# Four graph layers on one core: the first layer's value products split into float32r, and some work of the last layer moved by one step

## The diff under test

In the first layer the probabilities and the values are split into a high and a low float32r part, and the product of four tiles is made from three float32r products (high by high, high by low, low by high). ScalarE evicts the transposed tile to a two-deep buffer `P32`; GpSimd makes the high part with a copy (for the eighth tile of a batch ScalarE does) and the low part with a subtraction; VectorE makes the low part of the values. The negation of the row maximum moves from GpSimd to ScalarE. The masking no longer has a buffer of its own. Evictions, row scaling and normalization of a batch come one or more steps later. Half of the adjacency casts move one batch on, four tiles of the transposed adjacency are kept in bfloat16 and widened by GpSimd after the layer, and the second layer's first products are put between the last value products. In the last layer the eviction of pairs, the scaling of rows, the copies of the transposed `x` and the refinement of the normalization come one step later.

```diff
+                    if k.cur and r >= 6 or k.prev and r <= 5:
+                        u = (r - 6) % NT
+                        quad, part = u // 4, u % 4
+                        bb, q = (b, p) if r >= 6 else (b - 1, 1 - p)
+                        if part == 0:
+                            pe.wait_ge(A["split_ok"], bb * NT + 4 * quad + 4)
...
+                        high, low = hsplit[q][:, 0], hsplit[q][:, 1]
+                        for m in (2 * part, 2 * part + 1):
+                            ph, pl = PS[quad][0][:, m, :], PS[quad][1][:, m, :]
+                            nc.tensor.matmul(psO[:], high[:, m, :], ph, start=(m == 0), stop=False)
+                            nc.tensor.matmul(psO[:], high[:, m, :], pl, start=False, stop=False)
+                            mm = nc.tensor.matmul(psO[:], low[:, m, :], ph, start=False, stop=(m == NT - 1))
...
-                        for m in (2 * j, 2 * j + 1):
-                            mm = nc.tensor.matmul(psO[:], hN[:, q, m, 0:C], PT[:, hq, m, :],
-                                                  start=(m == 0), stop=(m == NT - 1))
...
+                        if k.prev or r >= 3:
+                            act.wait_ge(A["split_ok"], s - 2)
...
+                            if t in HIGH_ON_ACT:
+                                nc.scalar.copy(PS[t // HT][0][:, ms, cols_n], v4(psT[half][:]))
+                            nc.scalar.copy(P32[:, t % 2, ms, :], v4(psT[half][:])).then_inc(A["pt_done"], 1)
                     if k.cur:
                         i = p * NT + r
+                        act.wait_ge(A["w_done"], b * NT + r + 1)
+                        alone(act)
+                        nc.scalar.activation(negmax[:, i:i + 1], rowmax[:, i:i + 1], ACT.Copy,
+                                             scale=-1.0).then_inc(A["nm_ok"], 1)
                         act.wait_ge(A["nm_ok"], b * NT + r + 1)
-                        nc.scalar.activation(T[:, r % 4, :], T[:, r % 4, :], ACT.Exp, bias=negmax[:, i:i + 1],
+                        nc.scalar.activation(T0[:, r % 4, :], T0[:, r % 4, :], ACT.Exp, bias=negmax[:, i:i + 1],
                                              accum_out=sums[:, i:i + 1]).then_inc(A["exp_done"], 1)
...
+                nc.vector.scalar_tensor_tensor(hsplit[q][:, 1, ts, :], v4(psB[:]), 1.0 / DOWN,
+                                               hsplit[q][:, 0, ts, :].bitcast(F32), ALU.mult,
+                                               ALU.subtract).then_inc(A["hn_ok"], 1)
...
+            def split(k, r):
+
+                high, low = (PS[r // HT][part][:, :, r % HT * P:(r % HT + 1) * P] for part in range(2))
+                full = P32[:, r % 2]
...
+                if r not in HIGH_ON_ACT:
+                    nc.gpsimd.tensor_scalar(high, full, 1.0, 0.0, ALU.mult, ALU.add).then_inc(A["high_ok"], 1)
+                    pool.wait_ge(A["high_ok"], k.b * (NT - len(HIGH_ON_ACT)) + r + 1 - sum(t < r for t in HIGH_ON_ACT))
                     alone(pool)
...
+                nc.gpsimd.tensor_tensor(low, full, high.bitcast(F32), ALU.subtract).then_inc(A["split_ok"], 1)
...
+            l0(end, range(2))
+            pe.wait_ge(alo_ok, 1)
+            pe.wait_ge(tri_ok, HT)
+            neighbours(0, range(HT, NT), HT, HT - 1)
+            l0(end, range(2, 7))
+            pe.wait_ge(w1_ok, 2)
+            pe.wait_ge(tri_ok, NT)
+            neighbours(0, range(HT), HT, HT - 1)
...
+                    if k.cur and r in (5, 7):
+                        pair(b, (r - 5) // 2, k.index)
+                    if k.prev and r in (1, 3):
+                        pair(b - 1, 2 + r // 2, k.index)
+                    if k.prev and r in (2, 6):
+                        ln_exp(b * 2 - 2 + r // 6, r // 6)
...
-                    if k.prev and r == 0:
-                        pair(b - 1, 2, k.index)
-                    if k.prev and r == 2:
-                        pair(b - 1, 3, k.index)
-                    if k.nxt and r == 0:
+                    if k.prev and r in (0, 4) and k.index != B:
+                        rows(b - 1, r // 4)
+                    if k.nxt and r == 1:
                         x_turned(b * 2 + 4, 1)
...
-                    if k.cur and r in (4, 6):
-                        pair(b, r // 2 - 2, k.index)
```

More of the change, by code:

```diff
@@ L52, in later_batches, with middle_batches, deep_batches @@
         body(Batch(b, b // 2, b % 2, count))
+def middle_batches(eng, count, body):
+    body(Batch(1, 0, 1, count))
+    with eng.Fori(0, (count - 4) // 2) as i:
+        body(Batch(i * 2 + 2, i + 1, 0, count))
+        body(Batch(i * 2 + 3, i + 1, 1, count))
+    for b in range(count - 2, count):
+        body(Batch(b, b // 2, b % 2, count))
 def after(eng, count, body):
     body(Batch(count, count // 2, 0, count))
+def deep_batches(eng, count, body):
+    before(eng, count, body)
+    for b in range(2):
+        body(Batch(b, 0, b, count))
+    with eng.Fori(0, (count - 4) // 2) as i:
+        body(Batch(i * 2 + 2, i + 1, 0, count))
+        body(Batch(i * 2 + 3, i + 1, 1, count))
+    for b in range(count - 2, count):
+        body(Batch(b, b // 2, b % 2, count))
 def for_batches(eng, count, body):
@@ L82, in graph_layers @@
         AT = sb("AT", [P, NT, N], F32R)
+        PH = sb("PH", [P, NT, HN], F32R)
         agHL = sb("agHL", [P, 2, N], F32R)
         G = sb("G", [P, NT, N], BF16)
+        with nc.sbuf_tensor("at01", [P, 2, N], BF16) as at01:
+            pass
         dinvb = sb("dinvb", [P, N])
@@ L282, in scores, with h_back, back @@
                 mm.then_inc(A["scores_done"], 1)
-            def body(k):
+            def h_back(half):
+                for t in range(half * HT, half * HT + HT):
+                    mm = nc.tensor.transpose(psB[:, t % HT * P:(t % HT + 1) * P], hT32[:, t * P:(t + 1) * P], ident[:])
+                mm.then_inc(A["hn_ps"], 1)
+            def back(b, h):
+                pe.wait_ge(A["ot_done"], b * 2 + h + 1)
+                for t in range(HT):
+                    tr = nc.tensor.transpose(psB[:, t * P:(t + 1) * P], OT0[:, h, t * P:(t + 1) * P], ident[:])
+                tr.then_inc(A["back_done"], 1)
@@ L285, in body @@
+            def body(k, steps=range(NT)):
                 b, p = k.b, k.p
-                for r in range(NT):
+                for r in steps:
                     s = b * NT + r
-                    if k.index == B and r == 1:
+                    if k.index == B and r == 0:
                         pe.wait_ge(dinv_ok, 1)
+                        pe.wait_ge(A["w_done"], B * NT)
                         for t in range(NT):
-                            tr = nc.tensor.transpose(psS[0][:, t * P:(t + 1) * P],
+                            tr = nc.tensor.transpose(psS[1][:, t * P:(t + 1) * P],
@@ L335, in body @@
[L335 to L343, removed]
+                    if k.prev and r == 3:
+                        if k.nxt:
@@ L344, in body @@
                             pe.wait_ge(h32_ok, b * 2 + 4)
                         else:
[L346 to L350, removed]
+                            pe.wait_ge(A["y0_ok"], b * 2 - 2)
+                        back(b - 1, 0)
@@ L351, in body @@
+                    if k.prev and r == 6:
+                        if k.nxt:
+                            pe.wait_ge(A["hn_ok"], b * 2 + 4)
+                        else:
+                            pe.wait_ge(A["y0_ok"], b * 2 - 1)
+                        back(b - 1, 1)
                     if not k.nxt:
                         continue
-                    if r in (3, 4):
+                    if r in (0, 1):
                         if k.index == -1:
                             pe.wait_ge(w0_ok, 2)
[L356 to L360, removed]
+                        if r == 0:
+                            pe.wait_ge(A["x_in"][0], b * 16 + 32)
+                            if k.cur:
@@ L367, in body @@
                         pe.wait_ge(h32_ok, b * 2 + 4)
-                        if r == 7:
+                        if r == 5:
                             pe.wait_ge(A["hn_ok"], b * 2 + 3)
                         elif k.prev:
[L371 to L374, removed]
@@ L409, in ln_exp, with norm @@
                                      scale=-0.5).then_inc(A["lnexp_done"], 1)
-            def body(k):
+            def norm(b, h):
+                act.wait_ge(A["newt_done"], b * 2 + h + 1)
+                alone(act)
+                for t in range(HT):
+                    n = nc.scalar.activation(xrow(b, h * HT + t), Y0[:, h, t, :], ACT.Identity,
+                                             bias=nbias[:, h, t:t + 1], scale=rstd[:, h, t:t + 1])
+                n.then_inc(A["norm_done"], 1)
@@ new lines, in adjt_tile, with g_tile @@
+            def adjt_tile(t):
+                act.wait_ge(at_in[t // 2], 16)
+                nc.scalar.activation(at_short[t] if t < HT else AT[:, t, :], X[:, t].rearrange("p t c -> p (t c)"),
```

(149 more changed lines are left out.)

284 lines of the change are left out of this document (143 added, 141 removed).

## The computation

```python
# first layer
h = einsum('bnc,cd->bnd', x, W) + b_lin
scores = einsum('bnd,bmd->bnm', h, h) * graph
scores = where(scores == 0.0, -1e16, scores)
out = einsum('bnm,bmd->bnd', softmax(scores, axis=2), h) + b
x = layernorm(x + out)
# last layer
Wh = einsum('bnf,fo->bno', x, W)
e = leaky_relu(s1[:, :, None] + s2[:, None, :])      # s1 = Wh @ a1, s2 = Wh @ a2
e = where(adj == 0, -inf, e)
x = layernorm(x + einsum('bij,bjo->bio', softmax(e), Wh))
```

## The kernel as it stood

| what | value |
|---|---|
| median of three runs | 821.6 us (821.5 to 822.63) |
| the profiled execution, its span | 821.34 us, 819.6 us |
| PE busy, over the span | 761.0 us (93%) |
| DVE busy | 616.0 us (75%) |
| ACT busy | 566.1 us (69%) |
| POOL busy | 242.7 us (30%) |
| granted TensorE clock, mean | 0.978 |

### Profiler output for the unedited kernel

How to read it: one execution, slowest core, us unless ns; L and a number is a source line. 1 busy time by engine, 2 the same in 40 slices (tenths; PEclk the granted TensorE clock), 3 DMA queues, 4 the chain that set the end, 5 groups by cost and what they waited for, 6 DMA issues and landing times.

```text
span 819.6 us, 13258 instructions
## 1 busy us (share of the span) xinstructions
PE 761.0 (93%) x3654; PEld 562.4 (69%) x3654; DVE 616.0 (75%) x1585; ACT 566.1 (69%) x1229; POOL 242.7 (30%) x299
## 2 busy tenths in 40 slices
PE   5899999999999999999988899999599999999985
PEld 3666766766666658887446577568478778878774
DVE  2667777778777866777678977635789898898994
ACT  6877686777778675666836923821598888888873
POOL 0110000000000000000114542553357868686752
PEclk7899999999999999999998999999899999999998
DMA  8432010110000000000000000010000111010001
GB/s 296 201 104 76 2 52 0 51 51 26 0 0 0 1 0 1 0 0 1 1 1 0 1 2 0 26 52 0 2 26 18 48 39 51 13 52 14 27 14 38
DMA packets 22973, 26.43 MB, mean 32 GB/s; under 512 B 1168, under 2 KB 18832, under 8 KB 22928
## 3 DMA queue, kind: packets, MB, share of 16 engines
q1 hardware_dynamic: 22928, 25.90, 9.3%
HBM read 17.50 MB, written 4.19 MB: 26 GB/s over the span
## 4 chain that ended last, share of the span: by engine, by line
PE 34%; DVE 12%; ACT 7%; issue 6%; POOL 3%; ACTq 0%; DVEq 0%; POOLq 0%
PE psS L1104 7%; PE psO L670 6%; PE psS L1189 6%; PE psT L603 3%; PE psS L1135 3%; ACT H L1297 2%; DVE arena L790 2%; DVE arena L797 2%; PE psS L622 2%; PE psB L587 1%; ACT arena L1299 1%; POOL arena L1041 1%; PE psT L1114 1%; POOL arena L1001 1%; POOL spare L1059 1%
## 5 line engine op out<-in xcount | busy, mean ns | idle before, releaser
L330 PE MATMUL psO<-arena 128*128 128x512 f32 x256 | 120.2, 593 | 0.0
L670 PE MATMUL psO<-arena 128*128 128x256 f32 x496 | 117.3, 379 | 0.0
L437 ACT COPY arena<-psT 128x512 f32<-128x512 f32 x128 | 68.9, 591 | 60.4 <-PE psT L314 60.4
L670 PEld LDWEIGHTS psO<-arena 128*128 128x128 f32 x496 | 89.9, 190 | 12.5 <-issue 2.9
L508 DVE SCALAR_TENSOR_TENSOR arena<-psS,G 128x1024 f32<-128x1024 f32 x64 | 77.8, 1216 | 23.3 <-PE psS L281 22.5
L797 DVE CUSTOM_DVE_ANT_0 arena<-arena,G 128x1024 f32<-128x1024 f32 x64 | 92.6, 1447 | 0.0
L694 ACT ACTIVATE arena<-arena,negmax 128x1024 f32<-128x1024 f32 x64 | 74.4, 1162 | 25.9 <-DVE negmax L797 25.5
L967 POOL TENSOR_SCALAR negmax<-rowmax 128x1 f32<-128x1 f32 x64 | 12.3, 193 | 263.2 <-DVE rowmax L514 263.2
L514 DVE CUSTOM_DVE_ANT_0 arena<-psS,arena 128x1024 f32<-128x1024 f32 x64 | 78.4, 1225 | 11.2 <-DVE arena L508 8.7
L603 PE MATMUL psT<-ident,arena 128*128 128x128 f32 x512 | 67.7, 275 | 13.6 <-ACT arena L747 12.3
L603 PEld LDWEIGHTS psT<-ident,arena 128*128 128x128 f32 x512 | 57.9, 141 | 27.6 <-issue 11.3
(11 more groups left out here) (190 smaller groups left out, 1509.3 us busy)
## 6 DMA issues: line engine op xcount, KB each, us to landing
arena<-xt_dram SPq DMA_DIRECT2D x8, 512.0 KB, 4.0
X<-adj_dram SPq DMA_DIRECT2D x4, 1024.0 KB, 10.4
X<-adjt_dram SPq DMA_DIRECT2D x4, 1024.0 KB, 12.3
X<-x_dram SPq DMA_DIRECT2D x8, 512.0 KB, 4.2
arena<-X SPq DMA_DIRECT2D x8, 512.0 KB, 2.9
out_dram<-arena SPq DMA_DIRECT2D x16, 256.0 KB, 2.3
wl2S<-wl_dram SPq DMA_DIRECT2D x1, 192.0 KB, 9.0
w1tS<-w1t_dram SPq DMA_DIRECT2D x1, 128.0 KB, 10.7
```

Of the source, the lines that this page charges most:

```text
L330: mm = nc.tensor.matmul(psO[:], hN[:, q, m, 0:C], PT[:, hq, m, :], start=(m == 0), stop=(m == NT - 1))
L437: nc.scalar.copy(PT[:, hq, half * HT:(half + 1) * HT, j * P:(j + 1) * P], v4(psT[half][:])).then_inc(A["pt_done"], 1)
L670: mm = nc.tensor.matmul(o, hN[:, q, m, 0:C], PT[:, pair // 2, m, pair % 2 * 2 * P:(pair % 2 + 1) * 2 * P], start=(m == 0), stop=(m == NT - 1))
```

## A guess before measuring

The prediction took TensorE to set the first layer's pace, with all four engines at 90% and more after the change; tiles -12, layer's end -2, start +1 and last layer -3 gave 821.6 - 16 = 805.6 us, predicted 805, range 792 to 819.

## Timing with the edit

Slower: a run takes 0.88% more time than it did.

The changed kernel took 828.98 us (median of four runs, 827.69 to 830.14) against 821.55 us before: a ratio of 1.0088, 95% interval 1.007 to 1.0105. Faster was forecast, and it is slower by 7 us.

A forecast was written before the change was run, and what follows sets the result against it.

The forecast's parts named there:

- VectorE's load: First layer: VectorE has 31 us of work in TensorE's 40 us and gains the values' low halves, for which no time was given.
- the tiles: First layer: with all four engines at 90% and more, 4.25 us a tile, a gain of 64 x 0.19 = 12 us.
- TensorE's saving: First layer: products per row tile go from 1.72 to 1.44 us, saving 18 to 22 us over 64 tiles if TensorE stays limit.
- The way to slower: First layer: GpSimd's split, slowed by VectorE's SBUF use, takes 4.7 us a tile; 17 us longer, 834 in all; slower: chance 0.17.
- the second bound: First layer: ScalarE, with negation, wait of about 0.4 us and eviction pairs, reaches 35.6 us per nine tiles against TensorE's 37.
- The end of the layer: First layer's end: neighbours' products fill waits, about -2 us.
- The last layer: Last layer: later eviction of pairs gives back about a third of TensorE's 9.2 us of eviction waits in six batches, -3 us.
- The start: First layer's start: adjacency casts move into later batches, about +1 us.

## Review

### Why the prediction was wrong

**The main cause.** The kernel is 7 us slower because the first layer's part costs some 18 us and the last layer's part gives back 11. In the first layer GpSimd's new splitting and VectorE's operations with two inputs in SBUF do not run together: an operation of VectorE that begins during GpSimd's stands until GpSimd's ends. VectorE's subtraction for the next batch took 2.15 us in the mean in place of 0.75, and from 50 to 265 us each one that began during GpSimd's subtraction ended 0.54 to 0.56 us behind it. With GpSimd splitting only an eighth of each tile the kernel took 808.8 us, a ratio of 0.9856 to the kernel before, against 829.0 us and 1.0088 with the full split; with one input of VectorE's subtraction in PSUM, and GpSimd's work whole, it took 819.8 us. So the waits at this one subtraction are worth 7 of the 19 us that the full split costs. In the profiled executions the kernel with the full split and that with an eighth of it differ by 20 us: some 10 lie ahead of the eighth batch, 6 in it and 4 behind it.

**The step that failed is VectorE's load.** The prediction took VectorE's 31 us of 40, named the low halves of the values without a price (two operations of 0.69 us per batch), and counted no waits on GpSimd. In fact the next batch's subtraction rose from 0.75 to 2.15 us, twice a batch, and the first small operation of the normalization's refinement from 0.16 to 0.84, twice a batch: 2 x 1.39 + 2 x 0.68 = 4.1 us a batch, more than the 2 to 3 us that TensorE was to save. VectorE came to 36.8 us of 40 in the mean from 80 to 240 us, and TensorE waited behind it. For the first layer -13 us was forecast (-12 for the tiles, -2 at the end, +1 at the start) and 18 more were measured: some 13 of the 31 us between them lie in the first seven batches, the others in the eighth batch and at the layer's end.

**TensorE's saving was right, and was used up.** Three float32r products for one float32 product of two passes were to save 18 to 22 us over 64 tiles, or 2.2 to 2.8 a batch. TensorE's busy time fell from 40.0 to 37.7 us of 40, which is some 2 us a batch, but a batch took 35.5 us against 35.3. The forecast was 4.25 us a tile, 34.0 a batch. With VectorE's subtraction freed from GpSimd a batch took 34.0 us, and with the split cut 33.7. That it fits so well is in part luck: 4.25 was set between 4.1 and 4.44 and not added up from rows. The kernel's time does not follow it either: with the split cut to an eighth it took 808.8 us, as with the last layer's part alone (808.4). The eighth batch then begins 4.4 us earlier than there (255.2 us for 259.6), but takes 33.7 us against 29.1. What lengthens the eighth batch, beside GpSimd, was not isolated.

**The way to slower was named with the roles exchanged.** The prediction's way to slower had GpSimd held by VectorE, to 4.7 us a tile, and the first layer 17 us longer. The size came near the 18 us measured, by another mechanism. GpSimd kept its time, 1.05 to 1.08 us in the mean for the copy and 2.40 for the subtraction (only copies that began during VectorE's subtraction took 1.22), and VectorE's short operations waited for GpSimd's long ones. The trace of the kernel before had shown both sides in its last layer: VectorE's operation with two inputs in SBUF (line 797) took 1.21 to 2.19 us, and GpSimd's addition (line 1041) 1.26 to 2.25 us, the longer time where it began during that operation. The Trainium skill says in "SBUF — State Buffer", section "Who interferes with whom", that a VectorE instruction with two SBUF inputs contends with a GpSimd instruction that reads SBUF, and that the order of issue decides which of them is blocked. The trace agrees: VectorE's subtraction, begun during GpSimd's, ended 0.54 to 0.56 us after it all ten times.

**ScalarE was not the limit.** The prediction made ScalarE the second bound, with the negation and its wait at an estimated 0.4 us a tile, for which it gave no row. In the trace after, the exponential starts 0.25 us after the negation. Leaving out three quarters of ScalarE's normalization in the first layer moved the batch by 0.2 us and the kernel to 826.0 us, a ratio of 1.0068 (1.0047 to 1.0089) against 1.0088.

**The end of the layer was forecast at -2 us and cost 15.** The eighth batch, from first to last masking, grew from 29.1 to 39.3 us, and the way from there to the end of the second layer's first stage by 5.1 us. The scaling of the second layer's operand was put ahead of the last masking, and there took 5.84 us between GpSimd's splits in place of 2.19. With it put back behind the last masking the eighth batch took 34.5 us and the kernel 825.0, a ratio of 1.0041. Moreover VectorE stood for 10.4 us before a copy whose target memory GpSimd had first to free. With that copy moved back in the list the way behind the last masking fell by 3.1 us and the time to a ratio of 1.0065 (1.0044 to 1.0086), which the times alone do not tell from the changed kernel. TensorE's granted clock on that way was 0.93 in the mean against 1.00 before. How much of the 5.1 us this makes was not isolated, nor how much of the end is GpSimd's own length on the way to the last products, and not waits at SBUF.

**The last layer was right in kind and too small.** Forecast was -3 us, a third of the 9.2 us that TensorE waits for ScalarE's evictions of transposed tiles in six batches. The last layer's part alone made the kernel 808.4 us, a ratio of 0.9868 (0.9842 to 0.9894), 11 us less. The term was mis-sized: these waits are gone, and 3.2 us of waits for pairs came in their place; ScalarE's own 15.0 us of waits for pair products, which were not in the sum, fell to 0.4 us. A batch fell from 28.4 to 27.2 us. Which of the moved operations did it was not tried.

**The start** was forecast at +1 us and was +1.1. The agreement is luck: up to the first masking the kernel before took 17.0 us and, with the last layer's part alone, 16.5; the changed kernel took 18.1 us and the runs made from it 18.3 to 19.6.

### What to carry to other kernels

Before work is given to an idle GpSimd, list VectorE's operations with two inputs in SBUF that will run beside it, and add for each the part of GpSimd's instruction that it may have to wait out; here an operation on 8 columns waited as long (2.28 us) as one on 512 (2.15 in the mean). Put one of the two inputs in PSUM, or the operation where GpSimd rests, before the split is priced. Price the last batch and the layer's end by themselves: here they cost 15 us where the steady batches lost little. And sum each part of a mixed change apart: here a loss of 18 us hid a gain of 11.

### What the runs showed of the hardware that was not expected

A wait at SBUF is recorded as the instruction's own busy time and not as idle time: the same operations on 8 columns show 0.17 us or up to 2.28 us. It does not take two inputs in SBUF: a scalar operation with a single one (line 934, 8 columns), begun during GpSimd's copy, took 0.94 us and ended 0.02 us behind it. GpSimd's subtraction of 128 x 1024 kept its 2.40 us beside VectorE's work; an addition of that size took 2.38 in the second layer of the kernel before. The granted clock stayed at 1.00 in the steady batches although TensorE's busy time fell from 40.0 to 37.7 us of 40; in the 8.7 us from the last masking on, where TensorE had stood for 5.23 us, it was 0.61.
